# The last relu outputs: rounding moved to ScalarE, and a second PSUM bank for the second products

## The chip, the cores and the metric

One core of one Trainium2 chip. The metric is the device time of one execution in microseconds (us), as the median of the runs given. Matmuls run on TensorE (PE; its weight loads are PEld). The other engines are VectorE (DVE), ScalarE (ACT) and GpSimd (POOL); SyncE (SP) only issues transfers.

## The reference, cut to what matters

```python
x = L0_attn_x                                  # (4, 1024, 128)
h = _layernorm(x) * (1 + ca) + sa
x = x + ga * attention(h)                      # 16 heads of 8
h = _layernorm(x) * (1 + cb) + sb
x = x + gb * moe(h)
# moe(x), t of 4096 rows x 128, 8 experts, the best 2 of each row:
t = x @ W_in + b_in
route = ...                                    # softmax of t @ W_gate, top 2, normalised
mid = relu(einsum('nd,edh->neh', t, W1) + b1)  # 512 hidden columns per expert
eout = einsum('neh,ehd->ned', mid, W2) + b2
out = einsum('ne,ned->nd', route, eout) @ W_out + b_out
```

## The kernel before, in words

The 4096 rows are worked in 8 halves of 512. Attention runs in 256 cycles (32 units of one half and four heads, eight cycles each). From cycle 47 (`FIRST_UP`) one expert step is added to each cycle: a block is one expert of one half, there are 64 blocks of 4 steps, 256 steps in all. Attention ends with cycle 255 (`CYCLES`), so steps 209 to 255 run behind it, alone, but for the second stage of the last half (division by the softmax sums, projection, layer norm, `win`, logits and routing), which is laid over cycles 256 to 273. This stretch is called the tail below; the rest of the kernel is not touched by the diff.

Step `f` does this:

- `up(f)` on PE: three matmuls (high by high, low weight by high, high weight by low; both factors are split into a rounded part and a rest) of one 128-wide slice of W1 into one of three PSUM banks taken in turn.
- ACT reads the bank once, adds the bias, applies relu and writes `mid`, of which there are two buffers. It waits until step f - 2 is split (`mid_split`).
- The split: `mid_hi` is `mid` rounded, `mid_lo` is `mid - mid_hi`. POOL does both for steps up to 208, DVE for the tail (`split_mid`). The two have six buffers.
- `down(f)` on PE, three steps behind `up`: three matmuls into bank 6 (`D_BANK`), which gathers the four steps of a block.

After step 4n + 3 DVE multiplies the bank by the routing weights into `weighted` (`weigh(n)`), and POOL adds that to `accT` (`add_weighted`). In the kernel before, `down(4(n+1))` waits for `weigh(n)`, because it writes the same bank. Behind the last block of a half, `fin` multiplies `accT` by `wout_g` on PE, DVE adds the residual, and the half is stored.

```python
def order(c): ...           # one list for each cycle, walked by every engine in its own queue
DOWN_AFTER = 3; MIDS = 6; A_SLOTS, B_SLOTS = 3, 3
D_BANK, O_BANK = 6, 7       # O_BANK gathers attention's output until cycle 255
R = dict(load=1, invert=3, den=4, proj=5, moments=6, norm=7, turn=9, win=10, logits=11, gate=12, rturn=16, b2=17)
```

In a tail cycle every engine takes the second-stage pieces first (PE: `p_den` in cycle 260, `p_proj` 261, `p_turn` 265, `p_win` 266, `p_logits` 267, `p_rturn` 272, `p_b2` 273, `fin` of the half before in 275), then `up`, then `down`. DVE takes the pieces, then `weigh` if a block ends, then the small steps of `second_steps` (the inverse of the sums in 259, moments in 262 and 263, the normed rows in 264, the routing in 268 to 271), and `split_mid` of the cycle's step last. Queues are served in order, so an instruction that waits holds all behind it. Weights are reloaded for every block, 1 MB, two blocks ahead.

Of the kernel before, what the change touches and what calls it, by code (L numbers as in the profile page):

```python
# [8 lines left out]
ACT = mybir.ActivationFunctionType  # L9
ALU = mybir.AluOpType  # L10
# [13 lines left out]
CH = DM // P  # L24
# [10 lines left out]
UNITS = B * 2 * NG  # L35
PER = NT
CYCLES = UNITS * PER
LEAD = 12
HALVES = B * 2
FIRST_UP = 2 * PER * 2 + 15  # L40
BLOCKS = HALVES * E
UPS = BLOCKS * CH
DOWN_AFTER = 3
MIDS = 6
WARM = 256
LAST = FIRST_UP + UPS + 10
# [5 lines left out]
def half_start(h):  # L52
    return (h + 1) * NG * PER
# [24 lines left out]
for h in range(HALVES):  # L78
    for name in ("den", "proj", "turn", "win", "logits", "rturn", "b2"):
        EXTRA[half_start(h) + R[name]].append(("p_" + name, h))  # L80
    EXTRA[FIRST_UP + DOWN_AFTER + (h + 1) * E * CH + 1].append(("fin", h))

def split_by_vector(f):

    return FIRST_UP + f >= CYCLES
# [9 lines left out]
def order(c):  # L97
# [3 lines left out]
    if 0 <= c - FIRST_UP < UPS:  # L101
        experts.append(("up", c - FIRST_UP))
    if 0 <= c - FIRST_UP - DOWN_AFTER < UPS:
        experts.append(("down", c - FIRST_UP - DOWN_AFTER))
    now = [("quad", c, 0)] if scores else []
# [11 lines left out]
A_AT, B_AT = {}, {}  # L117
# [42 lines left out]
def build(nc, a, out):  # L160
    with ExitStack() as ctx:
# [5 lines left out]
        def sig(name):  # L167
            if name not in sems:
                sems[name] = ctx.enter_context(nc.semaphore(name))
            return sems[name]  # L170

        def need(eng, name, n):
            if n > 0:
                eng.wait_ge(sig(name), n)
# [32 lines left out]
        b1T = sb("b1T", [P, E * CH])  # L207
# [26 lines left out]
        w_hi = sb("w_hi", [P, 2, DM + CH * C], F32R); w_lo = sb("w_lo", [P, 2, DM + CH * C], F32R)  # L234
        route_bc = sb("route_bc", [P, 2, HALF])
# [14 lines left out]
        with ExitStack() as early:  # L250
            x_all = early.enter_context(nc.sbuf_tensor("x_all", [P, B * NT, C], F32))
            hT = early.enter_context(nc.sbuf_tensor("hT", [P, B, N], F32))
            w_raw = early.enter_context(nc.sbuf_tensor("w_raw", [P, 2, DM + CH * C], F32))
        mid_hi = sb("mid_hi", [P, MIDS, HALF], F32R); mid = sb("mid", [P, 2, HALF])
        mid_lo = sb("mid_lo", [P, MIDS, HALF], F32R); weighted = sb("weighted", [P, 2, HALF])
        accT = sb("accT", [P, 2, HALF]); y = sb("y", [P, 2, HT, C])

        def bank(i):
            return ps[:, i, :]
# [4 lines left out]
        def b_bank(key):  # L264
            return bank(A_SLOTS + B_AT[key] % B_SLOTS)

        D_BANK, O_BANK = 6, 7

        def tiles(at):
            return at.rearrange("p (t c) -> p t c", c=C)  # L270
# [39 lines left out]
        def _(sp):  # L310
# [72 lines left out]
            for c in range(-LEAD, LAST):  # L383
# [37 lines left out]
                for h in range(HALVES):  # L421
# [13 lines left out]
                    if r == R["rturn"] + 1:  # L435
# [4 lines left out]
                        sp.dma_start(route_dram[h % 2], routeT[:, :]).then_inc(sig("route_stored"), 16)  # L440
                    if c == FIRST_UP + DOWN_AFTER + (h + 1) * E * CH + 2:
                        sp.wait_ge(sig("y_ready"), h + 1)
# [14 lines left out]
        def _(pe):  # L457
# [12 lines left out]
            def in_parts(to, w, w_other, x, x_other, start, stop):  # L470

                mm(to, w, x, start=start, stop=False)  # L472
                mm(to, w_other, x, start=False, stop=False)  # L473
                return mm(to, w, x_other, start=False, stop=stop)  # L474
# [47 lines left out]
            def down(f):  # L522
                n, i = f // CH, f % CH
                if i == 0:
                    pe.wait_ge(sig(f"w2_loaded{n % 2}"), 32 * (n // 2 + 1))
                    need(pe, "weighed", n)
                pe.wait_ge(sig("mid_split"), f + 1)
                w = slice(DM + C * i, DM + C * (i + 1))
                in_parts(bank(D_BANK), w_hi[:, n % 2, w], w_lo[:, n % 2, w], mid_hi[:, f % MIDS, :], mid_lo[:, f % MIDS, :],
                         i == 0, i == CH - 1).then_inc(sig("down_done"), 1)  # L530

            def turn(b, f):
# [110 lines left out]
            for i, chunk in enumerate((0, 1, 3, 4)):  # L643
                m = mm(ps[:, 1, B * i:B * (i + 1)], wmod[:, chunk * C:(chunk + 1) * C], siluT[:, :], start=True, stop=True)
            m.then_inc(sig("mod_done"), 1)
            for t in range(NT):
                pe.wait_ge(sig("x_normed"), t + 1)
                m = nc.tensor.transpose(ps[:, 2 + t // 4, P * (t % 4):P * (t % 4 + 1)], x_all[:, t, :], ident[:, :])
# [8 lines left out]
            for t in range(NT):  # L657
                m = mm(ps[:, t // 4, P * (t % 4):P * (t % 4 + 1)], hT[:, 0, P * t:P * (t + 1)], wqkv[:, 2 * C:3 * C], start=True, stop=True)
# [3 lines left out]
            for i, chunk in enumerate((2, 5)):  # L662
                for b in range(B):
                    m = mm(ps[:, 2 + i, C * b:C * (b + 1)], silu_bc[:, b, :], wmod[:, chunk * C:(chunk + 1) * C], start=True, stop=True)
# [5 lines left out]
            for c in range(-LEAD, LAST):  # L670
                for piece in order(c):
# [4 lines left out]
                    elif piece[0] == "mturn":  # L676
                        w = piece[1]
# [20 lines left out]
        def _(act):  # L698
            act_fn = nc.scalar.activation

            def drain(key, dst, func, part=slice(0, P), cols=slice(0, HALF), src=None, **kw):
                act.wait_ge(sig("b_filled"), B_AT[key] + 1)
                return act_fn(dst, b_bank(key)[part, cols] if src is None else src(b_bank(key)), func, **kw).then_inc(sig("b_drained"), 1)  # L703
# [62 lines left out]
            for c in range(-LEAD, LAST):  # L766
                for piece in order(c):
                    if piece[0] == "quad":
                        quad(*piece[1:])
                    elif piece[0] == "pv" and piece[1] % PER == PER - 1:  # L770
                        o_move(piece[1] // PER)
                    elif piece[0] == "mturn":
                        w = piece[1]
                        need(act, f"max_rows{w % 2}", 32 * (w // 2))
                        drain(piece, mrows[:, w % 2, :], ACT.Copy, slice(0, 32), slice(0, P))
                    elif piece[0] == "turn":
                        b, f = piece[1:]
                        drain(piece, hT[:, b, HALF * f:HALF * (f + 1)], ACT.Identity, scale=mod_col[:, 1, b:b + 1], bias=mod_col[:, 0, b:b + 1],
                              accum_out=hsum[:, b * 2 + f:b * 2 + f + 1])
                    elif piece[0] == "qk":  # L780
                        b, r, f = piece[1:]
                        need(act, "qk_split", 4 * (b - 2) + 2 * r + f + 1)
                        drain(piece, qk_raw[:, r, HALF * f:HALF * (f + 1)], ACT.Identity, scale=qk_scale[:, r:r + 1])
                    elif piece[0] == "v":
                        b, f = piece[1:]
                        drain(piece, v_heads[:, b, 4 * f:4 * f + 4, :, 0:HD], ACT.Copy,
                              src=lambda at: at.rearrange("p (t h d) -> p t h d", h=H, d=HD))
                    elif piece[0] == "up":
                        f = piece[1]
                        e = f // CH % E  # L790
                        need(act, "mid_split", f - 1)
                        drain(piece, mid[:, f % 2, :], ACT.Relu, bias=b1T[:, e * CH + f % CH:e * CH + f % CH + 1])
                    elif piece[0] in KA:
                        ka(piece)
                    elif piece[0] not in ("down", "warm"):
                        second_stage(piece)
                if c == KA["kpsi"] + 5:
                    act.wait_ge(sig("ka_psi"), 1)
                    act_fn(psi[:, :, :], psq[:, :, :], ACT.Gelu).then_inc(sig("ka_gelu"), 1)
                for h in range(HALVES):  # L800
                    if c == half_start(h) + R["gate"] + 1:
                        act.wait_ge(sig("logits_shifted"), h + 1)
                        need(act, "routed", h)
                        act_fn(pr[:, :, :], lg[:, :, :], ACT.Exp).then_inc(sig("logit_exps"), 1)
# [3 lines left out]
        def _(dve):  # L808
            ch = Chain(dve, sig("dve_steps"))
            tt, tsc, stt = nc.vector.tensor_tensor, nc.vector.tensor_scalar, nc.vector.scalar_tensor_tensor  # L810
# [157 lines left out]
            def weigh(n):  # L968
                dve.wait_ge(sig(f"route_loaded{n % 2}"), 16 * (n // 2 + 1))
                need(dve, "moe_added", n - 1)  # L970
                dve.wait_ge(sig("down_done"), CH * (n + 1))
                tt(weighted[:, n % 2, :], bank(D_BANK), route_bc[:, n % 2, :], ALU.mult).then_inc(sig("weighed"), 1)  # L972

            def split_mid(f):

                dve.wait_ge(sig("b_drained"), B_AT["up", f] + 1)
                need(dve, "mid_split", f)
                dve.wait_ge(sig("down_done"), f - MIDS + 1)
                s = f % MIDS
                ch.link(nc.vector.tensor_copy(mid_hi[:, s, :], mid[:, f % 2, :]))  # L980
                tt(mid_lo[:, s, :], mid[:, f % 2, :], mid_hi[:, s, :].bitcast(F32), ALU.subtract).then_inc(sig("mid_split"), 1)  # L981

            def fold_gates(c, gap):
# [96 lines left out]
        def _(pool):  # L1080
# [96 lines left out]
            for c in range(-LEAD, LAST):  # L1177
                if c >= -4 and (c + 4) % PER == 0 and (c + 4) // PER < UNITS:
                    split_max((c + 4) // PER)
                n = c - FIRST_UP - DOWN_AFTER  # L1180
                if n > 0 and n % CH == 0 and n // CH <= BLOCKS:
# [43 lines left out]
```

## Time and profile before

| | before |
|---|---|
| median of three runs | 1147.04 us (1145.91 to 1148.01) |
| the profiled execution | 1147.7 us |
| its span in the trace | 1145.9 us |
| mean granted TensorE clock | 0.963 |

The span runs from the first to the last instruction in the trace; some 1.8 us of the time lie around it. In what follows a time such as 1109.12 is a place in the span.

### The profile page before, as it was taken

The numbers are of one execution on the slowest core, as the hardware profiler recorded it, in microseconds if no ns is written. First come the engines' busy times: TensorE is split into PE (matmuls) and PEld (weight loads), VectorE is DVE, ScalarE is ACT, GpSimd is POOL, SyncE is SP. The second block draws the span as 40 slices with busy tenths as digits, with TensorE's granted clock in tenths as the row PEclk, the third lists the DMA queues.
The fourth block names the chain that finished last, engine by engine and source line by source line (L and its number), as shares of the span: only waits on it lengthen the run. The fifth ranks groups of instructions, "written<-read, shape, count | busy, mean of one in ns | idle before, by whom it ended". The sixth has DMA issues, their size and how long they took to land.

```text
span 1145.9 us, 19395 instructions
## 1 busy us (share of the span) xinstructions
PE 1056.0 (92%) x6342; PEld 512.5 (45%) x6342; DVE 863.0 (75%) x1611; ACT 778.2 (68%) x1438; POOL 646.3 (56%) x817
## 2 busy tenths in 40 slices
PE   4568889989999999999999999999999999999797
PEld 3233333434454445444544445444544454445565
DVE  6856788877787778877788778877887778704797
ACT  2057778767876787778777777778777777785342
POOL 3814366236666566656666666666666756563221
PEclk9569999989999999999999999999999999999899
DMA  4515656524443444344443434344444432334363
GB/s 122 157 42 172 198 185 220 190 66 139 109 123 95 142 122 134 104 124 127 130 123 104 139 116 124 86 133 128 129 123 134 130 117 85 112 110 137 113 210 111
DMA packets 91258, 147.93 MB, mean 129 GB/s; under 512 B 14372, under 2 KB 32600, under 8 KB 91160
## 3 DMA queue, kind: packets, MB, share of 16 engines
q1 hardware_dynamic: 91160, 146.70, 42.6%
q8 instruction: 52, 0.85, 0.3%
q14 instruction: 46, 0.38, 0.1%
HBM read 114.54 MB, written 31.59 MB: 128 GB/s over the span
## 4 chain that ended last, share of the span: by engine, by line
PE 73%; DVE 14%; ACT 4%; issue 3%; DMA 2%; POOL 1%; SPq 1%; DVEq 0%; POOLq 0%; ACTq 0%
PE ps L508 18%; PE ps L493 17%; PE ps L472 12%; PE ps L474 9%; PE ps L473 9%; DVE mxp L820 7%; ACT probs L703 3%; DVE mid_lo L981 3%; DVE weighted L972 1%; PE ps L498 1%; PE ps L596 1%; DVE mid_hi L980 1%; PE ps L692 1%; PE ps L636 1%; PE ps L615 1%
## 5 line engine op out<-in xcount | busy, mean ns | idle before, releaser
L820 DVE TENSOR_REDUCE mxp<-ps 128x1 f32<-128x512 f32 x1024 | 655.7, 684 | 181.0 <-PE ps L493 169.5
L703 ACT ACTIVATE probs<-ps 128x512 f32<-128x512 f32 x1024 | 556.0, 595 | 242.9 <-PE ps L498 242.2
L493 PE MATMUL ps<-K,Q 24*128 24x512 f32 x1024 | 266.1, 515 | 61.1 <-DVE mxp L820 30.0
L508 PE MATMUL ps<-probs,V 128*32 128x512 f32 x2048 | 277.2, 614 | 0.2 <-ACT probs L703 0.2
L1106 POOL TENSOR_TENSOR mid_lo<-mid,mid_hi 128x512 fp32r<-128x512 f32 x209 | 267.1, 1278 | 16.7
L493 PEld LDWEIGHTS ps<-K,Q 24*128 24x128 f32 x1024 | 100.9, 189 | 371.3 <-DVE mxp L820 311.0
L498 PE MATMUL ps<-Q,K 32*128 32x512 f32 x1024 | 260.1, 501 | 0.0
L1105 POOL CAST mid_hi<-mid 128x512 fp32r<-128x512 f32 x209 | 127.7, 611 | 213.8 <-ACT mid L703 213.6
L703 ACT ACTIVATE mid<-ps,b1T 128x512 f32<-128x512 f32 x256 | 177.0, 691 | 48.0 <-PE ps L474 25.2
L472 PE MATMUL ps<-t_hi,w_hi 128*128 128x512 f32 x256 | 124.8, 488 | 0.0
L1114 POOL TENSOR_TENSOR accT<-accT,weighted 128x512 f32<-128x512 f32 x64 | 83.6, 1307 | 71.3 <-DVE weighted L972 71.3
L472 PE MATMUL ps<-mid_hi,w_hi 128*128 128x512 f32 x256 | 103.0, 403 | 6.7 <-issue 6.1
L498 PEld LDWEIGHTS ps<-Q,K 32*128 32x128 f32 x1024 | 97.5, 184 | 14.5 <-ACT probs L703 13.6
L474 PE MATMUL ps<-mid_lo,w_hi 128*128 128x512 f32 x256 | 102.6, 401 | 0.0
L474 PE MATMUL ps<-t_lo,w_hi 128*128 128x512 f32 x256 | 102.5, 400 | 0.0
L473 PE MATMUL ps<-t_hi,w_lo 128*128 128x512 f32 x256 | 101.8, 398 | 0.0
L473 PE MATMUL ps<-mid_hi,w_lo 128*128 128x512 f32 x256 | 101.6, 397 | 0.0
L972 DVE TENSOR_TENSOR weighted<-ps,route_bc 128x512 f32<-128x512 f32 x64 | 44.1, 689 | 53.0 <-PE ps L474 53.0
L472 PEld LDWEIGHTS ps<-t_hi,w_hi 128*128 128x128 f32 x256 | 48.1, 188 | 55.0 <-issue 31.7
L508 PEld LDWEIGHTS ps<-probs,V 128*32 128x32 f32 x2048 | 40.7, 109 | 63.9 <-ACT mid L703 33.1
L472 PEld LDWEIGHTS ps<-mid_hi,w_hi 128*128 128x128 f32 x256 | 48.5, 189 | 23.2 <-issue 10.6
L473 PEld LDWEIGHTS ps<-mid_hi,w_lo 128*128 128x128 f32 x256 | 49.0, 191 | 11.5
(185 smaller groups left out, 846.2 us busy)
## 6 DMA issues: line engine op xcount, KB each, us to landing
w_hi<-w_dram SPq DMA_DIRECT2D x128, 256.0 KB, 3.0
w_lo<-w_dram SPq DMA_DIRECT2D x128, 256.0 KB, 4.4
route_bc<-route_dram SPq DMA_DIRECT2D x64, 256.0 KB, 4.3
K<-k_dram SPq DMA_DIRECT2D x128, 96.0 KB
o_dram<-oT SPq DMA_DIRECT2D x32, 256.0 KB, 2.0
Q<-q_dram SPq DMA_DIRECT2D x128, 48.0 KB
w_raw<-in_L_ffn_W SPq DMA_DIRECT2D x16, 256.0 KB, 4.3
w_dram<-w_hi SPq DMA_DIRECT2D x8, 512.0 KB, 2.7
```

The source lines that it names most:

```text
L472: mm(to, w, x, start=start, stop=False)
L473: mm(to, w_other, x, start=False, stop=False)
L474: return mm(to, w, x_other, start=False, stop=stop)
L493: mm(a_bank(("max", c, k, i)), Q[wm % BUFS][s, P * nt:P * (nt + 1)], K[wm % BUFS][s, HALF * mh:HALF * (mh + 1)], start=True, stop=True).th ...
L498: mm(b_bank(("exp", c, k, i)), K[w % BUFS][s, P * mt:P * (mt + 1)], Q[w % BUFS][s, :], start=True, stop=True).then_inc(sig("b_filled"), 1)
L508: m = mm(ps[STRIP * j:STRIP * (j + 1), O_BANK, :], V[:, w // (2 * NG), at:at + STRIP], probs[:, c % 2, j, :], start=(mt == 0), stop=(mt == ...
L703: return act_fn(dst, b_bank(key)[part, cols] if src is None else src(b_bank(key)), func, **kw).then_inc(sig("b_drained"), 1)
L820: red(mxp[:, wm % 2, i // 2, i % 2, 2 * k + j:2 * k + j + 1], a_bank(("max", c, k, j)), X, ALU.max).then_inc(sig("a_drained"), 1)
L972: tt(weighted[:, n % 2, :], bank(D_BANK), route_bc[:, n % 2, :], ALU.mult).then_inc(sig("weighed"), 1)
L1105: ch.link(copy(mid_hi[:, s, :], mid[:, f % 2, :]))
L1106: tt(mid_lo[:, s, :], mid[:, f % 2, :], mid_hi[:, s, :].bitcast(F32), ALU.subtract).then_inc(sig("mid_split"), 1)
L1114: tt(accT[:, h % 2, :], accT[:, h % 2, :], weighted[:, n % 2, :], ALU.add).then_inc(sig("moe_added"), 1)
```

## The change

In the tail ACT reads the up bank twice. The first read writes relu's output rounded (`mid_hi`) and raises a new semaphore, `mid_rounded`; the second is the read that was there. DVE no longer rounds and only subtracts. ACT takes over the wait for a free `mid_hi` buffer. From block 53 on odd blocks gather in `O_BANK` instead of `D_BANK`, and a block waits only for the weighing of the last block that used its own bank.

```diff
+FIRST_LATE = CYCLES - FIRST_UP
...
+        def d_bank(n):
+            return O_BANK if n % 2 and FIRST_UP + DOWN_AFTER + CH * n > CYCLES else D_BANK
+        def last_in_bank(n):
+            return max((m for m in range(max(0, n - 2), n) if d_bank(m) == d_bank(n)), default=-1)
...
-                    need(pe, "weighed", n)
+                    if d_bank(n) == O_BANK:
+                        pe.wait_ge(sig("o_moved"), UNITS)
+                    need(pe, "weighed", last_in_bank(n) + 1)
...
-                in_parts(bank(D_BANK), w_hi[:, n % 2, w], w_lo[:, n % 2, w], mid_hi[:, f % MIDS, :], mid_lo[:, f % MIDS, :],
+                in_parts(bank(d_bank(n)), w_hi[:, n % 2, w], w_lo[:, n % 2, w], mid_hi[:, f % MIDS, :], mid_lo[:, f % MIDS, :],
...
                         need(act, "mid_split", f - 1)
+                        if split_by_vector(f):
+                            act.wait_ge(sig("down_done"), f - MIDS + 1)
+                            act.wait_ge(sig("b_filled"), B_AT[piece] + 1)
+                            act_fn(mid_hi[:, f % MIDS, :], b_bank(piece), ACT.Relu, bias=b1T[:, e * CH + f % CH:e * CH + f % CH + 1]).then_inc(sig("mid_rounded"), 1)
                         drain(piece, mid[:, f % 2, :], ACT.Relu, bias=b1T[:, e * CH + f % CH:e * CH + f % CH + 1])
...
-                tt(weighted[:, n % 2, :], bank(D_BANK), route_bc[:, n % 2, :], ALU.mult).then_inc(sig("weighed"), 1)
+                tt(weighted[:, n % 2, :], bank(d_bank(n)), route_bc[:, n % 2, :], ALU.mult).then_inc(sig("weighed"), 1)
...
             def split_mid(f):
-
+                s = f % MIDS
                 dve.wait_ge(sig("b_drained"), B_AT["up", f] + 1)
+                dve.wait_ge(sig("mid_rounded"), f - FIRST_LATE + 1)
                 need(dve, "mid_split", f)
-                dve.wait_ge(sig("down_done"), f - MIDS + 1)
-                s = f % MIDS
-                ch.link(nc.vector.tensor_copy(mid_hi[:, s, :], mid[:, f % 2, :]))
                 tt(mid_lo[:, s, :], mid[:, f % 2, :], mid_hi[:, s, :].bitcast(F32), ALU.subtract).then_inc(sig("mid_split"), 1)
```

## Rows read from the trace of the kernel before

**Rows 1.** Windows: length; PE, PEld, DVE, ACT, POOL busy; clock; DMA share, GB/s.
```profile
1066.00:1068.00 2.00, 2.00 (x6) 1.19 (x4) 0.71 (x2) 0.66 (x1) 0.00 (x0) 0.50 0.00 0
...
1096.00:1134.59 38.59, 35.09 (x146) 26.61 (x145) 36.16 (x56) 16.99 (x25) 8.44 (x7) 1.00 0.60 191
```

**Rows 2.** Timeline of one even block: start, us, instruction, idle before it.
```profile
1108.36 0.68 DVE L972 TENSOR_TENSOR weighted<-ps,route_bc 128x512 f32<-128x512 f32 x1
1108.95 0.42 DVE L980 CAST mid_hi<-mid 128x512 fp32r<-128x512 f32 x1
1109.12 1.40 POOL L1114 TENSOR_TENSOR accT<-accT,weighted 128x512 f32<-128x512 f32 x1 [4.96 <-DVE weighted L972]
1109.40 1.67 DVE L981 TENSOR_TENSOR mid_lo<-mid,mid_hi 128x512 fp32r<-128x512 f32 x1
1109.45 0.39 PE L473 MATMUL ps<-mid_hi,w_lo 128*128 128x512 f32 x1
...
1114.57 0.40 PE L474 MATMUL ps<-t_lo,w_hi 128*128 128x512 f32 x1
```

**Rows 3.** Timeline of ACT in the attention cycles, two rows in sequence.
```profile
702.08 1.08 ACT L703 ACTIVATE probs<-ps 128x512 f32<-128x512 f32 x2 [0.42 <-PE ps L498]
703.05 0.69 ACT L703 ACTIVATE mid<-ps,b1T 128x512 f32<-128x512 f32 x1
```

**Rows 4.** A subtraction; then all of POOL's L1142: min/median/max ns, first and last start.
```profile
1061.21 0.69 DVE L981 TENSOR_TENSOR mid_lo<-mid,mid_hi 128x512 fp32r<-128x512 f32 x1
...
L1142 POOL TENSOR_TENSOR rstd<-rstd,root x8: 1036/1037/1452, 216.5 to 1061.3; 128x4 f32<-128x4 f32 x8
```

**Rows 5.** Timeline of the last half's second stage up to `p_turn`, and behind it.
```profile
1046.42 1.41 POOL L1114 TENSOR_TENSOR accT<-accT,weighted 128x512 f32<-128x512 f32 x1 [4.36 <-DVE weighted L972]
1049.54 0.55 DVE L914 RECIPROCAL den<-den 128x64 f32<-128x64 f32 x1
1050.14 2.00 PE L596 MATMUL ps<-den,sel 128*128 128x64 f32 x16 [1.37 <-DVE den L914]
1060.50 0.37 DVE L924 BATCH_NORM_AGGREGATE mv<-st 128x2 f32<-128x6 f32 x4
1064.01 0.66 PE L610 MATMUL ps<-ident,xn 128*128 128x128 f32 x4 [3.46 <-DVE xn L931]
1066.10 0.63 PE L473 MATMUL ps<-mid_hi,w_lo 128*128 128x512 f32 x1
1066.52 0.63 PE L474 MATMUL ps<-mid_lo,w_hi 128*128 128x512 f32 x1
```

**Rows 6.** Timeline of the routing stretch, up to `p_rturn`.
```profile
1073.41 1.67 DVE L981 TENSOR_TENSOR mid_lo<-mid,mid_hi 128x512 fp32r<-128x512 f32 x1
1077.62 0.47 PE L472 MATMUL ps<-mid_hi,w_hi 128*128 128x512 f32 x1 [1.93 <-issue]
1083.11 0.60 PE L626 MATMUL ps<-ident,route 128*8 128x128 f32 x4 [1.86 <-DVE route L966]
```

**Rows 7.** Timeline from `weigh(55)` and `fin` of half 6 to the end.
```profile
1087.88 0.69 DVE L972 TENSOR_TENSOR weighted<-ps,route_bc 128x512 f32<-128x512 f32 x1 [1.50 <-PE ps L474]
1090.10 1.16 PE L636 MATMUL ps<-wout_g,accT 128*128 128x128 f32 x8 [0.48 <-POOL accT L1114]
1096.37 0.47 PE L472 MATMUL ps<-mid_hi,w_hi 128*128 128x512 f32 x1 [0.23 <-issue]
1134.59 0.47 PE L472 MATMUL ps<-mid_hi,w_hi 128*128 128x512 f32 x1 [0.54 <-issue]
1138.38 0.40 PE L474 MATMUL ps<-mid_lo,w_hi 128*128 128x512 f32 x1
1138.91 0.69 DVE L972 TENSOR_TENSOR weighted<-ps,route_bc 128x512 f32<-128x512 f32 x1 [1.16 <-PE ps L474]
```

**Rows 8.** SP's last weight issue of a block; `w_lo` between 1096 and 1134.
```profile
1109.24 0.43 SPq L360 DMA_DIRECT2D w_lo<-w_dram  x1
...
DMA to landing us min/median/max: 3.7/4.2/5.2
```

## The prediction

> **What bounds the kernel now.** The diff changes nothing before step 209, so I went straight to the end of the span. First the windows: from 1096.00 to 1134.59 PE is busy 35.09 of 38.59 us at full clock, DVE 36.16, ACT only 16.99 [rows 1]. Two engines look full, so the timeline of one block has to say which waits for which. A block takes 6.37 us: 1096.37 to 1134.59 is six of them, 38.22 us [rows 7].
>
> PE's own work is 24 matmuls. From 1109.45 to 1114.57 lie 22 spacings, 0.2327 us each, so 24 need 5.58 us [rows 2]. The other 0.79 us PE stands ahead of the next block's `down`, which waits for `weigh`: 0.54 of idle is shown at 1134.59 [rows 7], and the rest is that a matmul's shown end lies behind the start of its follower. And `weigh` is late because DVE has no free moment. Its block is four rounds of cast 0.42 and subtraction 0.69, each with small gaps, and `weigh` 0.68; one of the subtractions, begun at 1109.40 while POOL's `accT` add of 1109.12 runs, takes 1.67 instead of 0.69: it ends 0.55 behind POOL's end [rows 2]. So DVE's round sets `weigh`, `weigh` holds PE, and the split holds ACT. ACT is far from full.
>
> Ahead of this lies the second stage of the last half, a chain through all engines in which PE waits three times: 1.37 us for the inverted sums, 3.46 for the normed rows, 1.86 for the routing [rows 5, 6]; it also waits 1.93 us for `weigh(54)` at 1077.62 [rows 6]. After the wait of 3.46 us the granted clock is 0.50, the lower level of 1.2 GHz, between 1066 and 1068 [rows 1].
>
> **What ACT's second read costs.** A relu lasts 0.69. Two exps in a row take 1.08 and the relu behind them starts 0.97 after the first: an ACT instruction starts about 0.11 before the end of the one ahead [rows 3]. Relu behind relu is not shown. Lower bound 0.69 - 0.11 = 0.58 from start to start, upper bound 0.71 (nothing overlaps and a semaphore costs 0.02). I take 0.58, since the row nearest to it is a relu with the same bias behind another read of PSUM. A step then costs ACT 1.16 and a block 4.64 us, hidden behind PE's 5.58; at 0.71 it is 5.68 and ACT bounds by 0.10 a block. The Trainium skill (ScalarE: Activation LUTs, What ACT_TABLE_LOAD costs) says that back-to-back activations overlap by about 93 ns; by that the spacing would be an estimated 0.60 and ACT's block 4.8 us, again hidden.
>
> **What DVE gains, and where POOL comes in.** The cast and its link go: DVE's block is 4 x 0.69 + 0.68 = 3.4 us, plus at most about 1 us of waiting for POOL. Now DVE has room. Let an `up` end at 0 in the step whose subtraction follows `weigh`. The `down` behind it ends 0.70 later and `weigh` starts 0.13 after that (1138.78 to 1138.91, [rows 7]), 0.84 to 1.52; POOL's add starts 0.08 later, at 1.60, and an instruction that is ready starts 0.09 before `weigh` ends (both as at 1108.36 to 1109.12, [rows 2]). ACT's pair starts at 0.10 and ends at 0.10 + 0.58 + 0.69 = 1.37, so the subtraction starts at 1.44, 0.16 before POOL. DVE was ahead of POOL at 1061.21: its 0.69 was not stretched, and POOL's instruction of the same moment took 1.45, not the usual 1.04, ending 0.90 behind DVE [rows 4]. So the subtraction keeps 0.69, to 2.13, and POOL's add (about 1.28 alone, 0.14 of it before it needs the data) ends at about 3.28. The next subtraction, due at 2.81, ends at 3.84 instead of 3.50; ACT's pair two steps on needs it at 4.29, and `down` later still. Nothing stalls. Should POOL be first, the subtraction ends at 3.44, that pair starts 0.6 late, and PE, with three banks ahead, still has some 1.3 us in hand. The Trainium skill (SBUF — State Buffer, Who interferes with whom) has issue order decide which of the two blocks, for the whole instruction; it speaks against the change only where an add is on the path, as below at `fin`.
>
> **The steady blocks.** With two banks `down(4n)` waits for `weigh(n-2)`, long done. The block falls from 6.37 to 5.58: 6 x 0.79 = 4.7 us, and 0.37 more in the block before them.
>
> **The second stage, step by step** (each figure is the lead over before at that place). The inverse of the sums stood at 1049.54 behind three casts and a stretched subtraction [rows 5]. Now `lo(210)` starts at 1046.26, 0.16 before the add of 1046.42, and ends at 1046.95; the add ends 1.15 later, at 1048.10, `lo(211)` 0.56 behind it, and the inverse starts at 1048.58: 0.96. PE was waiting for it, so it gains it whole. Behind the projection `lo(214)` again beats the add, unstretched and with no cast, and ends 2.3 us earlier; `lo(215)` is stretched in its stead, and the aggregates start at 1058.1 instead of 1060.50. POOL's inverse root takes as long as before, because a subtraction is again ahead of it. `p_turn` comes 2.4 earlier, at 1061.6. PE itself had only 0.96 and the 0.23 of a `weigh` less to do, so it has stood some 2.3 us instead of 3.46; I keep the low clock there.
>
> To the routing everything moves along, and three things more: `lo(218)` beats an add, `lo(220)` no longer has a cast ahead of it and ends at 1071.2 instead of 1075.08 (1073.41 + 1.67), and four casts leave the routing steps. Against it, `lo(221)` (0.4) and one routing step (1.1, as before) fall behind POOL. Route is ready about 4.3 us earlier, `p_rturn` at 1078.8. But PE no longer waits for `weigh(54)`: it ran dry at 1077.62 - 1.93 = 1075.69, now 2.4 earlier, and has three more products of 0.70 to do, to 1075.4, so it stands 3.4 us. After 3.46 the clock fell at 1064. Eight 512-column passes then cost 0.425 instead of 0.2327 each (1066.10 to 1066.52, [rows 5]), 1.6 us: lead 2.7.
>
> `fin` of half 6 waits for the add of block 55. `lo(226)` beats that add by 0.16, and it ends 0.26 later behind its `weigh` than before, when 1087.88 to 1090.10 was 2.22: lead 2.4. With 0.37 and 4.7: 7.5 at the start of `down(252)`.
>
> **The end.** 1134.59 to 1138.91 was 4.32 us, with two waits of PE for subtractions. Now `down(255)` waits for `lo(255)`, which falls behind an add; the same count as above gives 3.8: 0.5 more. Behind `weigh(63)` nothing changes.
>
> Sum: 8.0 us. Nothing else moves: the new waits are on counts long reached (`o_moved`, `down_done`), no transfer is added. The span 1145.9 becomes 1137.9, the profiled execution 1147.7 becomes 1139.7, and the median, 0.66 below it, 1139.0.
>
> **The rivals.**
> 1. *ACT sets the steady block.* If its reads don't overlap (5.68) and POOL also gets in first (0.65 a block late), a block takes 6.33 and only the second stage gains: 8.0 - 4.5 = 3.5 us, 1143.5. For it: no relu pair is shown. Against: the 0.11 in rows 3. Chance 0.12.
> 2. *Weights come late.* From the end of `down(4n+3)` (1107.9, two products before 1109.45 less the wait) PE has ten products to the `up` that needs the W1 issued last: 7.0 us less 0.2, where two waits of 0.79 stood besides. That `w_lo` is issued 1.3 after, at 1109.24, and lands 3.7 to 5.2 later [rows 8]: 5.0 to 6.5. Only 0.3 are left at worst, and the rate goes from 191 GB/s [rows 1] to about 218. If landings grow by 1 us, a block loses 0.7: gain 3.8, 1143.2. Chance 0.08.
> 3. *The clock does not fall* after one or both waits, since neither starts as it did: 1.6 us each, gain 9.6 to 11.2, 1135.8 to 1137.4. Chance 0.14.
> 4. *Slower: the clock falls ahead of `p_rturn` and stays low.* At 0.425 a block is 10.2 us, 3.8 above 6.37. Each matmul costs 0.19, so it decides from 42 matmuls (18 us) more than I counted: 1150 at twice that. Against: at 1066 it was back within 4.5 us, and PE has fewer waits afterwards. Chance 0.03.
> 5. *No net effect*, gains of DVE taken up by POOL contention everywhere: 0.02.
>
> **The numbers.** My own case has 0.61: 1136.5 to 1141.5, from 1.6 us for a clock stretch more or less, 1.1 for `lo(220)` losing to POOL, and 1 for the ACT bound. The range has to take in rival 3 and most of 1 and 2: 1135.5 to 1143.3, with a little under 2 in 10 outside. What a measurement of this kernel can tell from no change is 0.2%, 2.3 us. Faster 0.94, same 0.02, slower 0.04.
>
> **What would show it.** Behind the routing, `weighted` every 5.6 us and no PE wait ahead of an odd block; relu pairs 0.58 apart; `mid_lo` at 0.69 right behind `weigh` and the next stretched; `accT` adds near 1.7; `p_turn` at about 1061.6, `p_rturn` at 1078.8 after 3.4 us of standing PE, and a clock of 0.50 behind it. I am wrong if ACT waits for `mid_lo` in every block, if `up` waits for `w_hi` or `w_lo`, or if clock stretches lie elsewhere.

## The result, and the profile after

| | before | after |
|---|---|---|
| median | 1147.53 us (8 runs, 1144.32 to 1151.36) | 1138.68 us (8 runs, 1134.83 to 1141.37) |
| ratio of after to before | | 0.9919, 95% interval 0.9896 to 0.9941 |
| the profiled execution, and its span | 1147.7, 1145.9 us | 1137.84, 1136.0 us |
| mean granted TensorE clock | 0.963 | 0.966 |

The forecast was 1139.0 us. The kernel became 8.9 us faster by the medians and 9.9 by the two spans; the interval of the ratio allows 6.8 to 11.9. Part of the 9.9 is not the change. `weigh(51)` is the last `weigh` that the diff leaves in its place; it begins at 1045.65 before and at 1043.26 after, and in the eleven experiments below anywhere from 1039.91 to 1049.76. So this study compares what lies behind `weigh(51)`: 100.25 us to the end of the span before, 92.74 after, a gain of 7.51. The first changed read begins some 2 us ahead of that `weigh` and doesn't move it: from the first matmul of `up(209)` to it are 3.20 us in both kernels. It is no more than a mark in time: every figure "behind it" is a place in the span less its own.

Windows of the kernel after, columns as in [rows 1]: the low clock behind the normed rows, a stretch of steady blocks, and the last matmuls.

```profile
1060.00:1062.00 2.00, 2.00 (x7) 1.61 (x6) 0.00 (x0) 1.14 (x2) 0.00 (x0) 0.50 0.00 0
1090.00:1125.00 35.00, 35.00 (x151) 27.97 (x151) 23.23 (x33) 31.51 (x51) 10.15 (x7) 1.00 0.68 213
1129.00:1133.00 4.00, 1.92 (x8) 1.62 (x8) 0.60 (x1) 0.00 (x0) 1.26 (x1) 0.69 0.00 0
```

In [rows 1] PE was busy 35.09 of 38.59 us and DVE 36.16. Now PE is busy in all 35.00, DVE in 23.23, and ACT, which had 16.99, in 31.51. That looks nearly full, but reads can follow each other 0.58 apart (below), so its 51 reads need an estimated 29.6 us of the 35. PE has become the bound.

Timeline of one even block after, to be laid beside [rows 2] (DVE L972 is now L987, the subtraction L981 is L994, ACT's L703 is L714 and the new read is L806, POOL's L1114 is L1127).

```profile
1101.54 0.69 DVE L987 TENSOR_TENSOR weighted<-ps,route_bc 128x512 f32<-128x512 f32 x1
1102.15 0.68 DVE L994 TENSOR_TENSOR mid_lo<-mid,mid_hi 128x512 fp32r<-128x512 f32 x1
1102.23 0.69 ACT L806 ACTIVATE mid_hi<-ps,b1T 128x512 fp32r<-128x512 f32 x1
1102.31 1.68 POOL L1127 TENSOR_TENSOR accT<-accT,weighted 128x512 f32<-128x512 f32 x1 [3.91 <-DVE weighted L987]
1102.81 0.68 ACT L714 ACTIVATE mid<-ps,b1T 128x512 f32<-128x512 f32 x1
1103.52 1.01 DVE L994 TENSOR_TENSOR mid_lo<-mid,mid_hi 128x512 fp32r<-128x512 f32 x1 [0.69 <-ACT mid L714]
1107.13 0.69 DVE L987 TENSOR_TENSOR weighted<-ps,route_bc 128x512 f32<-128x512 f32 x1
```

From `weighted` to `weighted` it is 1107.13 - 1101.54 = 5.59 us, where a block took 6.37. ACT's two reads begin 0.58 apart and last 0.69 each. The subtraction behind `weigh` begins 0.16 ahead of POOL's add and keeps its 0.68; in [rows 2] one that began behind the add took 1.67. Now the add is the one that is stretched (1.68, where it was 1.40), and the subtraction after it runs into its end: 1.01.

The second stage after, in the order of [rows 5] and [rows 6], to `fin`; then the last four rows answer to [rows 7].

```profile
1046.17 0.54 DVE L929 RECIPROCAL den<-den 128x64 f32<-128x64 f32 x1
1046.77 2.00 PE L607 MATMUL ps<-den,sel 128*128 128x64 f32 x16 [0.37 <-DVE den L929]
1055.57 0.37 DVE L939 BATCH_NORM_AGGREGATE mv<-st 128x2 f32<-128x6 f32 x4
1059.12 1.11 PE L621 MATMUL ps<-ident,xn 128*128 128x128 f32 x4 [2.44 <-DVE xn L946]
1076.22 1.01 PE L637 MATMUL ps<-ident,route 128*8 128x128 f32 x4 [3.46 <-DVE route L981]
1084.88 1.16 PE L647 MATMUL ps<-wout_g,accT 128*128 128x128 f32 x8 [1.20 <-POOL accT L1127]
...
1124.52 0.39 PE L481 MATMUL ps<-mid_hi,w_hi 128*128 128x512 f32 x1
1128.26 0.69 DVE L987 TENSOR_TENSOR weighted<-ps,route_bc 128x512 f32<-128x512 f32 x1 [1.15 <-PE ps L483]
1130.35 1.92 PE L647 MATMUL ps<-wout_g,accT 128*128 128x128 f32 x8 [2.22 <-POOL accT L1127]
```

Each place less its kernel's own `weigh(51)` gives the lead at that place:

| place, us behind `weigh(51)` | before | after | lead | forecast |
|---|---|---|---|---|
| PE takes the inverted sums | 4.49 | 3.51 | 0.98 | 0.96 |
| `p_turn` | 18.36 | 15.86 | 2.50 | 2.4 |
| `p_rturn` | 37.46 | 32.96 | 4.50 | 4.3 |
| `fin` of half 6 | 44.45 | 41.62 | 2.83 | 2.4 |
| `down(252)` | 88.94 | 81.26 | 7.68 | 7.5 |
| `weigh(63)` | 93.26 | 85.00 | 8.26 | 8.0 |
| end of the span | 100.25 | 92.74 | 7.51 | 8.0 |

The waits of 2.44 and 3.46 us replace 3.46 and 1.86 (with 1.93 ahead of it) in [rows 5] and [rows 6]. The one place that goes against the forecast is the end: behind `weigh(63)` it took 7.0 us before and 7.74 after. The last row says why: the eight matmuls of the last `fin` last 1.92 us, and the window over them has a clock of 0.69. In the kernel before they waited as long and last 1.16:

```profile
1141.00 1.16 PE L636 MATMUL ps<-wout_g,accT 128*128 128x128 f32 x8 [2.22 <-POOL accT L1114]
```

### The profile page after: what moved, and what is told of

Same layout as the page of the kernel before. It is cut to its first block, busy times and chain, and to the rows that moved or that the text cites. A ratio compares the mean times of both kernels' runs of the same rounds, so it can differ in the third digit from the quotient of the medians.

```text
span 1136.0 us, 19400 instructions
## 1 busy us (share of the span) xinstructions
PE 1051.3 (93%) x6342; PEld 513.5 (45%) x6342; DVE 835.8 (74%) x1564; ACT 805.2 (71%) x1485; POOL 650.3 (57%) x817
## 4 chain that ended last, share of the span: by engine, by line
PE 77%; DVE 9%; ACT 5%; issue 3%; DMA 3%; POOL 2%; SPq 1%; POOLq 0%; DVEq 0%; ACTq 0%
PE ps L517 18%; PE ps L502 17%; PE ps L481 13%; PE ps L483 10%; PE ps L482 10%; DVE mxp L835 5%; ACT probs L714 3%; PE ps L507 1%; PE ps L607 1%; DVE weighted L987 1%; PE ps L647 1%; PE ps L556 1%; DMA o_dram<-oT 1%; PE ps L642 1%; PE ps L626 1%
## 5 line engine op out<-in xcount | busy, mean ns | idle before, releaser
L714 ACT ACTIVATE probs<-ps 128x512 f32<-128x512 f32 x1024 | 556.0, 595 | 241.0 <-PE ps L507 240.3
L714 ACT ACTIVATE mid<-ps,b1T 128x512 f32<-128x512 f32 x256 | 176.6, 690 | 0.6 <-PE ps L483 0.5
L1127 POOL TENSOR_TENSOR accT<-accT,weighted 128x512 f32<-128x512 f32 x64 | 86.6, 1352 | 62.3 <-DVE weighted L987 62.3
L987 DVE TENSOR_TENSOR weighted<-ps,route_bc 128x512 f32<-128x512 f32 x64 | 44.2, 690 | 54.4 <-PE ps L483 53.4
L994 DVE TENSOR_TENSOR mid_lo<-mid,mid_hi 128x512 fp32r<-128x512 f32 x47 | 35.6, 758 | 33.9 <-ACT mid L714 33.8
```

The lines of the kernel that those rows point to most:

```text
L987: tt(weighted[:, n % 2, :], bank(d_bank(n)), route_bc[:, n % 2, :], ALU.mult).then_inc(sig("weighed"), 1)
L1127: tt(accT[:, h % 2, :], accT[:, h % 2, :], weighted[:, n % 2, :], ALU.add).then_inc(sig("moe_added"), 1)
```

## The experiments

All figures of a row are of that kernel's own trace; the medians are over its timed runs, with the ratio to the kernel before on the same chip. There were 10 timed runs of each of e1 to e4, e8 and e10, and 7, 12, 6, 4 and 2 of e5, e6, e7, e9 and e11. The table begins with the kernel before and after again for comparison.

| kernel | `weigh(51)` to `weigh(63)` | to the end | steady block | median, us | ratio to before (95%) |
|---|---|---|---|---|---|
| before | 93.26 | 100.25 | 6.37 | 1147.53 | |
| after | 85.00 | 92.74 | 5.59 | 1138.68 | 0.9919 (0.9896 to 0.9941) |
| e1 rounding alone, one bank | 85.72 | 92.74 | 6.06 | 1139.13 | 0.9935 (0.9911 to 0.9958) |
| e2 banks alone | 97.08 | 104.09 | 6.36 | 1150.29 | 1.0035 (1.0012 to 1.0059) |
| e3 a third read | 98.29 | 106.09 | 6.94 | 1151.99 | 1.0037 (1.0018 to 1.0055) |
| e4 POOL first | 90.05 | 97.40 | 6.05 | 1144.81 | 0.9977 (0.9953 to 1.0000) |
| e5 after, PE kept running | 81.96 | 88.94 | 5.59 | 1137.21 | 0.9931 (0.9897 to 0.9965) |
| e6 banks from block 57 | 84.97 | 92.88 | 5.59 | 1138.46 | 0.9922 (0.9896 to 0.9947) |
| e7 e6, PE kept running | 82.09 | 89.05 | 5.59 | 1136.90 | 0.9920 (0.9891 to 0.9949) |
| e8 POOL first, 8 buffers | 89.74 | 96.72 | 5.59 | 1142.11 | 0.9950 (0.9924 to 0.9976) |
| e9 rounding alone, PE kept running | 84.92 | 91.89 | 6.06 | 1137.24 | 0.9907 (0.9877 to 0.9938) |
| e10 before, PE kept running | 91.86 | 98.85 | 6.37 | 1146.34 | 0.9974 (0.9959 to 0.9989) |
| e11 after, once more | 85.84 | 92.85 | 5.59 | 1138.28 | 0.9905 (0.9872 to 0.9938) |

The ratios were taken in three groups, each with its own median of before: e1 to e4 1146.24, e5 to e8 1146.95, e9 to e11 1149.01.

**e1, rounding without the second bank.**
```diff
-            return O_BANK if n % 2 and FIRST_UP + DOWN_AFTER + CH * n > CYCLES else D_BANK
+            return D_BANK
```

> The changed kernel with one bank for all blocks (ACT still rounds). If my sum is right, down of a block starts when weigh has ended: up end + 0.84 + 0.68 + 0.10 = 1.62 where PE could start at 1.23, so a block takes 5.58 + 0.4 = 6.0 us, and the tail from weigh(51) to weigh(63) is about 2.5 to 3.5 us longer than the 85.0 of the changed kernel. Rival (the bank carries the gain): the block stays at 6.37 us. Rival (the second bank is idle ornament): 5.6.

PE in two successive blocks, once per block:

```profile
1107.90 0.47 PE L481 MATMUL ps<-mid_hi,w_hi 128*128 128x512 f32 x1 [0.23 <-issue]
...
1113.95 0.47 PE L481 MATMUL ps<-mid_hi,w_hi 128*128 128x512 f32 x1 [0.23 <-issue]
```

A block takes 1113.95 - 1107.90 = 6.05 us; the 0.47 above 5.59 is the wait for `weigh` that one bank needs. So of the 0.78 per block, 0.31 comes from the rounding and, once that is there, 0.47 from the bank. But the tail up to `weigh(63)` was to be 2.5 to 3.5 us longer than that of the kernel after and is 0.72 longer, and to the end the two are equal (92.74). e9 takes that up.

**e2, the second bank without the rounding.**
```diff
-                        if split_by_vector(f):
-                            act.wait_ge(sig("down_done"), f - MIDS + 1)
-                            act.wait_ge(sig("b_filled"), B_AT[piece] + 1)
-                            act_fn(mid_hi[...], b_bank(piece), ACT.Relu, ...).then_inc(sig("mid_rounded"), 1)
...
-                dve.wait_ge(sig("mid_rounded"), f - FIRST_LATE + 1)
+                dve.wait_ge(sig("down_done"), f - MIDS + 1)
+                ch.link(nc.vector.tensor_copy(mid_hi[:, s, :], mid[:, f % 2, :]))
```

> The changed kernel with DVE rounding as before, but two banks. If DVE's round sets the block, it stays at 6.37 us although no weigh is waited for, PE waits for mid_lo instead, and weigh(51) to weigh(63) is within 1 us of the 93.3 of before. Rival (the bank carries the gain): block near 5.6, the tail near 86.

`weighted` and the matmul of the routing in its timeline, then its waits from 1095 to 1135 (sum, count and longest, us).

```profile
1080.76 1.01 PE L637 MATMUL ps<-ident,route 128*8 128x128 f32 x4 [5.15 <-DVE route L977]
...
1109.77 0.68 DVE L983 TENSOR_TENSOR weighted<-ps,route_bc 128x512 f32<-128x512 f32 x1
...
1116.12 0.68 DVE L983 TENSOR_TENSOR weighted<-ps,route_bc 128x512 f32<-128x512 f32 x1
```

```profile
ACT mid L714 <- DVE mid_lo L991: 20.5, 23, 2.0
```

The block stays at 6.35 us: DVE is full, ACT waits for its subtractions 23 times in 40 us, and no bank helps against that. It is even slower than before, which the expectation did not have, and all of that lies between two marks: `weigh(54)` to `weigh(55)` takes 14.83 us instead of 11.04. Freed of the wait for `weigh(54)`, PE does its products earlier and then stands 5.15 us in one piece, because the routing is no earlier (`p_rturn` at 37.55 behind `weigh(51)`, before 37.46). From inside this wait on the clock is low for 10.2 us, to 1089.35:

```profile
1080.00:1082.00 2.00, 1.25 (x6) 0.90 (x7) 1.63 (x6) 0.13 (x1) 0.00 (x0) 0.50 0.00 0
...
1084.00:1086.00 2.00, 2.00 (x3) 0.50 (x2) 0.99 (x2) 0.00 (x0) 0.00 (x0) 0.50 0.27 92
1086.00:1088.00 2.00, 2.00 (x5) 1.45 (x5) 0.00 (x0) 0.60 (x1) 0.00 (x0) 0.50 0.11 39
1088.00:1090.00 2.00, 2.00 (x7) 1.53 (x7) 0.67 (x2) 0.69 (x1) 0.00 (x0) 0.65 0.00 0
```

The kernel before had a low stretch here too, 3.4 us behind the wait of 1.93 for `weigh(54)`. It ended at 1081.70, before the routing came at 1083.11, so it lay under a wait that was there anyway (before, in the same columns):

```profile
1078.00:1080.00 2.00, 2.00 (x7) 1.56 (x6) 1.90 (x5) 0.00 (x0) 0.88 (x1) 0.57 0.80 272
```

In e2, and in the changed kernel, nothing covers it. The timed runs agree with that: their mean granted clock is 0.960 in e2 and 0.964 in the kernel before on the same chip.

**e3, a third read on ACT**, whose result nobody uses: it doubles the suspected cost.
```diff
+                            act_fn(probs[:, f // 4 % 2, f % 4, :], b_bank(piece), ACT.Relu, bias=b1T[...])
                             act_fn(mid_hi[:, f % MIDS, :], b_bank(piece), ACT.Relu, bias=b1T[...]).then_inc(sig("mid_rounded"), 1)
```

> The changed kernel with a third relu read by ACT for each tail step, its result unused. If back-to-back relus start 0.585 apart, ACT's block is 12 x 0.585 = 7.0 us, above PE's 5.58: a block of 7.0 to 7.3, the tail some 10 us longer than in the changed kernel. Rival (ACT has more room than that): block under 6.4. Rival (third read hidden like the second): 5.6.

```profile
1112.74 0.78 ACT L806 ACTIVATE probs<-ps,b1T 128x512 f32<-128x512 f32 x1
1113.32 0.77 ACT L807 ACTIVATE mid_hi<-ps,b1T 128x512 fp32r<-128x512 f32 x1
1113.89 0.78 ACT L714 ACTIVATE mid<-ps,b1T 128x512 f32<-128x512 f32 x1
1114.46 0.79 ACT L806 ACTIVATE probs<-ps,b1T 128x512 f32<-128x512 f32 x1
```

ACT never pauses: 0.58, 0.57, 0.57 from start to start, and twelve of them make 6.8 to 7.0, where the block measures 6.94. So a block is the larger of ACT's reads and PE's 5.59. The tail to `weigh(63)` is 13.3 us longer than after, not some 10: the 9.4 from `weigh(55)` on are the blocks, and the 3.9 ahead of it hold a low-clock stretch of 10.2 us in the routing part. The change's second read (8 x 0.58 = 4.64) is hidden with 0.95 us to spare. The Trainium skill (ScalarE: Activation LUTs, What ACT_TABLE_LOAD costs) has back-to-back activations overlap by about 93 ns; the rows of after agree, with 0.69 long and 0.58 apart, an overlap of 0.11.

**e4, POOL first:** the second subtraction behind each `weigh` waits until POOL's add is done.
```diff
                 dve.wait_ge(sig("mid_rounded"), f - FIRST_LATE + 1)
+                if f % CH == 2 and f >= 2 * CH:
+                    dve.wait_ge(sig("moe_added"), (f - DOWN_AFTER) // CH + 1)
```

> The changed kernel in which the subtraction behind each weigh waits until POOL's add has ended. If nothing in the steady blocks hangs on who takes the port first, the block stays at 5.6 (the subtraction then starts about 2.97 behind the up end instead of 1.44, ACT's pair two steps on 0.8 late, within PE's 1.2 us of slack), adds take 1.28 instead of 1.67; the second stage may lose up to 1 us a step where its small operations stand behind that subtraction. Rival (the order is what makes it work): a block of 6.2 or more.

```profile
1105.73 0.68 DVE L987 TENSOR_TENSOR weighted<-ps,route_bc 128x512 f32<-128x512 f32 x1
1106.49 1.29 POOL L1129 TENSOR_TENSOR accT<-accT,weighted 128x512 f32<-128x512 f32 x1 [4.76 <-DVE weighted L987]
1107.98 1.52 DVE L996 TENSOR_TENSOR mid_lo<-mid,mid_hi 128x512 fp32r<-128x512 f32 x2 [1.57 <-POOL accT L1129]
1108.71 0.69 ACT L806 ACTIVATE mid_hi<-ps,b1T 128x512 fp32r<-128x512 f32 x1 [1.31 <-DVE mid_lo L996]
...
1111.17 0.69 DVE L996 TENSOR_TENSOR mid_lo<-mid,mid_hi 128x512 fp32r<-128x512 f32 x1 [0.47 <-ACT mid L714]
1111.78 0.68 DVE L987 TENSOR_TENSOR weighted<-ps,route_bc 128x512 f32<-128x512 f32 x1
```

A loss of 0.46 us a block, where the prediction had none. The rows close to a loop: `weigh` to the add 0.76, the add 1.29, 0.20 to the subtraction, 0.73 until ACT has a free `mid` buffer and begins, 2.46 for ACT's four reads and the subtraction's start, 0.61 to the next `weigh`: 6.05. This loop goes through two `mid` buffers only, and it is longer than PE's 5.59. In the kernel after, where the subtraction does not wait for the add, the loop does not bind.

**e8, the same wait with 8 buffers instead of 2** between ACT and DVE (in `probs`, which is free in the tail).
```diff
-                        need(act, "mid_split", f - 1)
+                        need(act, "mid_split", f - 5 if split_by_vector(f) else f - 1)
...
-                        drain(piece, mid[:, f % 2, :], ACT.Relu, bias=b1T[...])
+                        drain(piece, mid_at(f), ACT.Relu, bias=b1T[...])
```

> The run in which the subtraction behind each weigh waits for POOL's add (6.05 us a block), with eight buffers for mid instead of two. If the 0.47 us come from the loop subtraction, ACT (held by two mid buffers), next weigh, add, subtraction, the deeper buffers open it and the block is 5.6. Rival (PE waits for the late subtraction itself, whatever ACT does): still 6.0.

```profile
1106.11 0.69 DVE L990 TENSOR_TENSOR weighted<-ps,route_bc 128x512 f32<-128x512 f32 x1
1108.38 2.34 DVE L999 TENSOR_TENSOR mid_lo<-probs,mid_hi 128x512 fp32r<-128x512 f32 x3 [1.57 <-POOL accT L1132]
1111.70 0.69 DVE L990 TENSOR_TENSOR weighted<-ps,route_bc 128x512 f32<-128x512 f32 x1
```

DVE waits the same 1.57 us for POOL, does three subtractions at once, and the block is 5.59. That shows the loop through the two buffers to be the cause. What remains lost lies mostly in the second stage: `weigh(55)` comes 43.21 behind `weigh(51)`, in the kernel after 39.16. Of these 4.05 us, 2.1 are the added wait, since e4, with the same wait, has 41.25; the other 2.0 went with the clock, which behind `p_rturn` was low for 10.2 us in e8 and for 3.4 in e4 after the same 3.53 us of waiting. The last block, `weigh(62)` to `weigh(63)`, loses 0.8 more (4.93 instead of 4.14).

**e5, PE kept running:** before each of the waits for the normed rows, the routing and the last sums PE does 4, 7 and 4 matmuls into a bank whose contents have already been read.
```diff
+FILL = dict(p_turn=4, p_rturn=7, fin=4)
...
+                if h == HALVES - 1 and name in FILL:
+                    used = "p_den" if name != "fin" else "p_logits"
+                    pe.wait_ge(sig("a_drained"), A_AT[used, h] + 1)
+                    for i in range(FILL[name]):
+                        mm(a_bank((used, h))[:, 0:WARM], ident[:, :], wmod[:, 0:WARM], start=True, stop=True)
```

> The changed kernel with matmuls of no use (256 columns, float32, about 0.43 us each) put where PE stands: 4 ahead of p_turn, 7 ahead of p_rturn, 4 ahead of the last fin. If the clock that falls after those waits costs what I count (about 1.2 us behind p_turn, 1.6 behind p_rturn, 0.75 at the last fin), the three stretches stay at 1.00 and the tail from weigh(51) to weigh(63) falls from 85.0 to 82 to 83, and the time behind it from 7.7 to 7.0. Rival: the clock falls all the same, or the wait is longer than the fillers, and the tail stays within 0.5 of 85.0.

```profile
1060.83 0.66 PE L627 MATMUL ps<-ident,xn 128*128 128x128 f32 x4 [0.70 <-DVE xn L952]
1076.49 0.60 PE L643 MATMUL ps<-ident,route 128*8 128x128 f32 x4 [0.44 <-DVE route L987]
```

```profile
1076.00:1088.00 12.00, 10.36 (x47) 7.43 (x47) 5.38 (x11) 7.11 (x12) 1.64 (x1) 1.00 0.43 137
```

The matmuls of `p_turn` take 0.66 instead of 1.11, the clock is 1.00 up to the last `fin`, and `weigh(63)` comes 3.0 us earlier in the trace, the end another 0.8. In the medians it can't be told from the kernel after: the intervals of the two ratios overlap almost wholly.

**e6, banks alternating only from block 57,** to see whether the early banks are what drives PE dry, **and e7, the same with e5's fillers.**
```diff
-            return O_BANK if n % 2 and FIRST_UP + DOWN_AFTER + CH * n > CYCLES else D_BANK
+            return O_BANK if n % 2 and n > BLOCKS - E else D_BANK
```

> The changed kernel with two banks only from block 57 on, that is only behind the routing. If the early second bank only lets PE run into a longer wait after which its clock falls, the second stage goes as in the run with one bank (weigh(55) at 37.3 or so behind weigh(51), not 39.2), and the blocks behind it take 5.58: weigh(63) at 82.5 to 83.3 instead of 85.0. Rival (the early bank is worth something by itself, or the clock falls all the same): 84.5 to 86.

> Both: two banks from block 57 on, and the fillers. If both act on the same clock stretches their gains don't add: weigh(63) at 81.5 to 82.8, the end as in the run with fillers. Rival (they are two different things): below 81.

```profile
1059.93 0.66 PE L621 MATMUL ps<-ident,xn 128*128 128x128 f32 x4 [1.40 <-DVE xn L946]
```

```profile
1079.62:1084.62 5.00, 5.00 (x12) 3.02 (x11) 0.97 (x2) 1.86 (x3) 0.20 (x1) 0.50 0.15 46
```

The wait ahead of `p_turn` fell to 1.40 and no low clock followed; `weigh(53)` stood 2.0 us ahead of the kernel after. But behind `p_rturn` the clock was low for 10.2 us, and at `weigh(55)` only 0.1 of the lead was left. `weigh(63)` was expected at 82.5 to 83.3 and came at 84.97. That does not settle what the early bank costs, though: up to block 57 e6 does the same as e1, and e1, after 2.24 us of waiting for the routing where e6 had 2.23, had a low stretch of only 3.4 us and `weigh(55)` at 37.26, e6 at 39.03:

```profile
1084.00:1086.00 2.00, 2.00 (x5) 1.08 (x6) 0.69 (x1) 0.69 (x2) 0.00 (x0) 0.88 0.35 123
```

This row is e1's, back near full clock at once; e6's row above is still at 0.50. What the runs do show is that with the clock held the late bank is no better than the early one: e7 (89.05) against e5 (88.94).

**e9, e1 with e5's fillers, and e10, the kernel before with fillers,** 5, 4 and 4 of them. **e11, the changed kernel once more.**
```diff
# e9: e5 with D_BANK for every block; e10, on the kernel before:
+FILL = dict(p_turn=5, p_rturn=4, fin=4)
```

> One bank, rounding on ACT, and the fillers: with the clock held at 1.00 the second bank should be worth what the steady blocks say, 0.47 us a block. Expected: weigh(63) 81.96 + 6 x 0.47 = 84.8 behind weigh(51), less up to 0.6 for the second stage, which with one bank starts a little earlier; 84.0 to 85.0. Rival (the bank is worth nothing even so): 82.

> The kernel before with fillers alone (5 ahead of p_turn, 4 ahead of p_rturn, 4 ahead of the last fin). Before, the clock fell behind the wait for p_turn and behind the wait for weigh(54) in the routing stretch, the second of which lies under the wait for the routing. Expected: p_turn's stretch stays at 1.00 and weigh(63) comes 1 to 1.5 us earlier, at 91.8 to 92.3 behind weigh(51) instead of 93.3; the blocks stay at 6.37. Rival (the fillers carry most of what the change brings): under 90.

> The changed kernel once more, for the spread of its tail: weigh(51) to weigh(63) 85.0 and 7.7 behind it in its first profile. If the lengths of the low-clock stretches are chance, these two differ by a us or more between profiles while the blocks stay at 5.59; if they follow from the schedule, the tail repeats within 0.3.

With the clock held at 1.00, rounding alone takes `weigh(63)` from 91.86 (e10) to 84.92 (e9), 6.94 us, and the bank from there to 81.96 (e5), 2.96. Together 9.9, against 8.26 without fillers. So in the traces the bank does earn its 0.47 a block. In the medians its 3 us do not show, with fillers (e9 1137.24, e5 1137.21) or without (e1 1139.13, after 1138.68): the intervals, 2.6 to 3.9 us to each side, are too wide for it. e1 ties with the kernel after in the profile because its clock behaved better. Its rows at the same two places:

```profile
1065.07 0.66 PE L621 MATMUL ps<-ident,xn 128*128 128x128 f32 x4 [1.41 <-DVE xn L946]
...
1080.72 0.70 PE L637 MATMUL ps<-ident,route 128*8 128x128 f32 x4 [2.24 <-DVE route L981]
```

PE stood 1.41 instead of 2.44, then 2.24 instead of 3.46: the one bank spreads its waits, and behind `p_turn` no low clock came. The timed runs point the same way: the mean granted clock is 0.965 in e1 and 0.963 in the kernel after. Whether the shorter waits are the reason is not shown, since the changed kernel too had no low clock there when it ran again as e11.

e10 also shows what fillers are worth where the medians can tell: its ratio is 0.9974 (0.9959 to 0.9989), less than the change brings.

e11 says how far such stretches are chance. It is the changed kernel again; PE's two waits, then windows behind the second:

```profile
1059.92 0.66 PE L621 MATMUL ps<-ident,xn 128*128 128x128 f32 x4 [2.43 <-DVE xn L946]
...
1075.57 0.60 PE L637 MATMUL ps<-ident,route 128*8 128x128 f32 x4 [3.45 <-DVE route L981]
```

```profile
1059.05:1064.05 5.00, 4.13 (x18) 3.14 (x19) 2.71 (x7) 3.13 (x5) 1.16 (x1) 1.00 0.22 66
...
1080.00:1084.00 4.00, 4.00 (x10) 2.82 (x10) 0.52 (x1) 1.86 (x3) 0.00 (x0) 0.50 0.10 35
```

The waits are the same to 0.01 us, yet behind the first no low clock came (in the first profile there was one of 3.4 us), behind the second it lasted 10.2 us (in the first, 3.4), and the last `fin` ran at 1.00, so that the end came 7.01 behind `weigh(63)`. `weigh(63)` is 0.84 later, 0.3 of it from one block of 6.10 us where the first profile had one of 5.81; the two whole tails differ by 0.1 us, as these differences happened to cancel.

## Why the prediction held, and where it did not

*The sum.* Forecast 8.0 us, measured 8.26 at `weigh(63)` and 7.51 at the end of the tail in the traces, 8.85 in the medians. That the median came within 0.4 us of the 1139.0 is partly luck: the stretches of low clock moved single places in the tail by 1 to 2 us between profiles of one schedule.

*ACT's spacing, 0.58.* Held: 0.58 to 0.59, and e3 turns it into a block length. Rival 1 fell with it.

*DVE and POOL.* The start 0.16 ahead of POOL, 0.69 kept for this subtraction, 1.03 for the next (measured 1.01), 1.68 for the add: all held. The Trainium skill (SBUF — State Buffer, Who interferes with whom) has issue order decide who is held up; the rows agree, with the subtraction at 0.68 where it begins 0.16 ahead of POOL's add, and at 1.67 in [rows 2] where it begins behind.

*"Should POOL be first ... PE ... still has some 1.3 us in hand."* This step failed. e4 made POOL first and lost 0.46 us a block; e8 showed that the loop runs through the two `mid` buffers. I had followed the late subtraction forward to PE's three banks, but not around to itself in the next block. It cost the forecast nothing, since in the kernel after the subtraction begins 0.16 to 0.17 ahead of the add in all eleven blocks of the tail in which the two meet. Rival 1 did put a price on POOL being first, 0.65 a block, but with ACT as the bound.

*The steady block.* 5.58 forecast, 5.59 measured. e1 and e2 say whose it is: 0.31 of the rounding and, given that, 0.47 of the bank; the bank alone is worth 0.01. The prediction named only the bank at this place.

*The second stage.* The leads 0.98, 2.50 and 4.50 lie within 0.2 of the forecast; so do the waits, 2.44 (2.3) and 3.46 (3.4), and low clocks came with both. The 1.6 us for the stretch behind `p_rturn` was a price taken from one stretch. e5 against the kernel after puts the low clock of the whole tail at 2.8 us to `weigh(63)` (3.0 less 0.2 for the block of 5.81), e10 against before at 1.4. The difference of 1.4 is near the 1.6 charged, for the reason seen at e2: before, the stretch in the routing part lay under a wait. But which stretch comes and how long it is does not repeat from run to run (e11), so this agreement is in part luck. Rival 3 came true for the first wait in e11, and the longer second stretch took the gain back: `weigh(55)` at 39.43, in the first profile 39.16.

*"Behind `weigh(63)` nothing changes."* This step failed in the profile compared: 7.74 instead of 7.0, because the clock had fallen to 0.69 by the last `fin` after PE's 2.22 us of waiting. In e11 it did not fall (7.01). The same wait of 2.22 us stands in the nine profiles without fillers: the last `fin` took 1.16 behind it in five (before, e1, e2, e8, e11) and 1.52 to 2.07 in four (after, e3, e4, e6). The changed kernel is in both groups, so this is the clock's chance rather than the change.

*Weights* (rival 2). Once in each of the two profiles of the changed kernel a block took longer, 5.81 us in this one and 6.10 in e11. The waits of its tail show it:

```profile
PEld ps L481 <- DMA w_lo<-w_dram: 0.4, 1, 0.4
```

The rate rose to 213 GB/s (forecast 218), and the margin of 0.3 us that the rival named is about as thin as it said; the stall never became regular.

*Rival 4* did not occur at its price, but its mechanism did: behind `p_rturn` the clock stayed low for 10.2 us in e11, and in e2, a change that shortens nothing else, such a stretch goes with a kernel 0.35% slower (0.12 to 0.59%).

What stays open: why the same wait goes with a low clock of 3.4 us in one run and of none, or of 10.2, in another; whether e5 is faster than the kernel after, where the traces say 3.8 us and the medians do not show it; whether the second bank pays in the median; and whether its early use costs anything through the clock. Where the time ahead of `weigh(51)` goes from run to run (1039.91 to 1049.76) wasn't studied.

## What to carry to other kernels

When one engine's round sets a loop, moving work to an idle engine pays only up to the next bound, and a second buffer pays only after that: of these two edits the second is worth 3 us behind the first, in the traces with the clock held, and less than nothing alone. Count it in the medians before you rely on it: there it did not show. Before calling a delay harmless, follow it once around the loop to its own start, through every pair of buffers. And when PE is made to wait in one piece instead of several, price the clock behind the wait too, as a range: it can give back all that was won.

## What the runs showed of the hardware

The low clock around a wait of PE is not a fixed toll. In the second stage of the profiles without fillers, these waits went with these stretches at 0.50 (a stretch begins between 1.6 us ahead of the end of its wait, in e2, and 0.8 behind it, in e11 and e8). The kernel before has 3.4 us with its wait of 3.46, and 3.4 with the 1.93 for `weigh(54)`.

| kernel | wait ahead of `p_turn`, low clock | wait ahead of `p_rturn`, low clock |
|---|---|---|
| after | 2.44, 3.4 us | 3.46, 3.4 us |
| e11 (the same kernel) | 2.43, none | 3.45, 10.2 us |
| e1 | 1.41, none | 2.24, 3.4 us |
| e6 | 1.40, none | 2.23, 10.2 us |
| e4 | 3.57, 3.4 us | 3.53, 3.4 us |
| e8 | 3.57, 3.4 us | 3.53, 10.2 us |
| e2 | 3.95, 3.4 us | 5.15, 10.2 us |

A stretch of 10.2 us instead of 3.4, behind the same wait, put `weigh(55)` back by 1.8 us (e6 against e1) and 2.0 (e8 against e4). A few unused matmuls inside the wait held the clock at 1.00 in all four kernels that had them at these places.

A third ACT read of the same bank lengthened each read's shown duration from 0.69 to 0.78 but not the spacing, 0.57 to 0.58: with ACT always ready, only the spacing counts.
